# Where the norm's last step, the weight splits and the first products of an attention kernel run during its prologue

## The chip, the cores and the metric

The kernel runs on one core of one Trainium2 chip. The metric is the device time of one execution in microseconds (us), the median of three runs. TensorE is called PE, VectorE DVE, ScalarE ACT, GpSimd POOL and SyncE SP.

## The reference

For each of 16 batches of 256 tokens with 128 features the kernel computes, in float32:

```python
xn = (x - mean(x)) / sqrt(var(x) + 1e-5)                  # over the 128 features
q, k, v = split(einsum('bse,ehd->bshd', xn, qkv_w) + qkv_b)   # 16 heads of 64
probs = softmax(causal_mask(q @ k.T / sqrt(64)))
attn = einsum('bqhd,hde->bqe', probs @ v, out_w) + out_b
prev = xn shifted by one token (zeros first)
xr, xk = mu_r * xn + (1 - mu_r) * prev, mu_k * xn + (1 - mu_k) * prev
ffn = sigmoid(xr @ W_r.T) * (square(relu(xk @ W_k.T)) @ W_v.T)
out = x + attn + ffn
```

## The kernel before, in words

**Steps.** A batch is worked in four steps (`s.t` 0 to 3) of four heads each. Every engine has a hand-written function `step_work(s)`, and `run` (L227) calls it for the steps -4 to 3 of the first turn (`START` is -4), for a loop over batches 1 to 14, and for the last turn. Steps with negative numbers are the prologue: only the work for batch 0 that lies "one batch ahead" exists in them. Nothing else orders the work: each engine runs its own list in the order written, and waits on semaphores.

**PE** in a step (L436): the scores of two pairs of heads (`score_pair`, L388), side jobs 0 and 1, the transposes of the step before's probabilities (`turn_head`, L402) for heads 0 and 1, side job 2, the transposes of heads 2 and 3, side job 3, then the output projection (L414) of three steps back and probabilities times v (L432) of two steps back. The side jobs (`JOBS`, L31) are the products for q and k of one pair of heads ("qk"), for v of four heads ("v"), the transposes of the normed input ("xT", L347) and the mixing layer's products. They write two banks in turn, `ps_side0` and `ps_side1`, and a job waits until ACT or DVE has emptied the bank from the job before.

**Split products.** The q, k and v products keep float32 precision by three products (`split_product`, L330): high parts, and each high part with the other operand's low part. The high part of a weight is a rounding copy (`upper_weights`, L467, on ACT), the low part a subtraction (`lower_weights`, L544, on DVE). The weights come in three loads, `CHUNKS`: heads 0 to 3, 4 to 7, 8 to 15 (called chunks 0, 1 and 2 here). Heads 0 to 3 are multiplied in step -1, heads 4 to 7 in step 0 (with v of heads 0 to 7), and chunk 2 is needed first by job ("qk", 4) in step 1. Before, ACT does chunks 0 and 1 at the end of step -4, ahead of the first input's copies, and chunk 2 at the end of step -1; DVE does its parts at the ends of steps -3, -2 and 0.

**The norm** of the next batch runs in the steps with `s.t` 1. DVE computes mean and variance (L602, L608). POOL computes `rstd` (L303, L306), subtracts the mean (L308) and multiplies (L312). PE transposes the result in the next step (L347), ACT copies it out as `xnT` and as its high part (L494, L495), DVE subtracts for the low part (L620), and then the products can start. POOL makes `x_step` of `xnT` (L320) for the mixing layer.

**POOL** otherwise builds the constants (L274 to L286) and normalises the probabilities of heads 1 and 3 (`norm_head`, L289); DVE does heads 0 and 2. **ACT** exponentiates (L507), copies q and k with their bias (L482), v (L487), and one head's turned probabilities; before its first side job it waits for four small loads (`small_in`: qkv_b, mu_r, mu_k, out_b). **SP** issues the loads: x of batch 0, the three chunks, w_r, w_k, w_v, out_w, then x of batch 1 as soon as `xn` is done.

Of the kernel before, what the change touches and what calls it, by code (L numbers as in the profile page):

```python
# [5 lines left out]
ALU = mybir.AluOpType  # L6
ACT = mybir.ActivationFunctionType
F32 = mybir.dt.float32
F32R = mybir.dt.float32r

P = 128
# [14 lines left out]
GROUP_COLS = GROUP * D  # L26
PAIRS_PER = GROUP // 2
START, LAST = -4, 2 * STEPS - 1

# [76 lines left out]
def build(nc, x, xT, qkv_w, qkv_b, out_w, out_b, w_r, w_k, w_v, mu_r, mu_k, outT):  # L106
    with ExitStack() as ctx:
# [29 lines left out]
        rstd = sb("rstd", [P, QB])  # L137
        centred = sb("centred", [P, QB, E])
        xn = sb("xn", [P, QB, E])
# [35 lines left out]
        consts_ready = sem("consts_ready")  # L175
        hi_ready = sem("hi_ready")
        weights_split = sem("weights_split")
        v_bias_done = sem("v_bias_done")
# [5 lines left out]
        rstd_done = sem("rstd_done")  # L184
        centred_done = sem("centred_done")
        xn_done = sem("xn_done")
# [86 lines left out]
        def _(pool):  # L273
# [13 lines left out]
            pool.wait_ge(consts_ready, CONSTS)  # L287

            def norm_head(s, k):  # L289
                if s.batch():  # L290
                    wait(pool, inv_done, s.heads(k))
                    for b, cols in enumerate(BLOCK_COLS):
                        block_probs = probs[:, s.t % 2, k, cols]
                        width = cols.stop - cols.start
                        last = pool.tensor_tensor(block_probs, block_probs,  # L295
                                                  inv_total[:, k, b:b + 1].to_broadcast([P, width]), ALU.mult)
                    last.then_inc(norm_pool, 1)

            def step_work(s):
                norm_head(s.back(1), 3)  # L300
                if s.t == 1 and s.batch(1):
                    wait(pool, mean_done, s.count(1, 2))
                    pool.tensor_tensor(var_eps[:], mean_var[:, :, 1], eps[:], ALU.add).then_inc(var_done, 1)  # L303
                    wait(pool, var_done, s.count(1, 2))
                    wait(pool, xn_done, s.count(1, 1))
                    pool.tensor_tensor(rstd[:], var_eps[:], rsqrt_exp[:], ALU.pow).then_inc(rstd_done, 1)  # L306
                    wait(pool, side_done["xT"], s.count(1, 1))
                    pool.tensor_tensor(centred[:], x_in[:], mean_var[:, :, 0:1].to_broadcast([P, QB, E]),  # L308
                                       ALU.subtract).then_inc(centred_done, 1)
                    wait(pool, rstd_done, s.count(1, 2))  # L310
                    wait(pool, centred_done, s.count(1, 2))
                    pool.tensor_tensor(xn[:], centred[:], rstd[:, :, None].to_broadcast([P, QB, E]),  # L312
                                       ALU.mult).then_inc(xn_done, 1)
                if s.t == 2 and s.batch():
                    wait(pool, relu_done, s.count(1, 1))
                    pool.tensor_tensor(k_act[:], k_relu[:], k_relu[:], ALU.mult).then_inc(k_act_done, 1)
                if s.t == 3 and s.batch(1):
# [3 lines left out]
                                       ALU.subtract).then_inc(step_done, 1)  # L321
                norm_head(s, 1)

            run(pool, step_work)

        @block.tensor
        def _(pe):
            pe.wait_ge(consts_ready, CONSTS)

            def split_product(out, weights, acts):  # L330
# [5 lines left out]
            def side_work(s, i):  # L336
# [11 lines left out]
                elif kind == "qk":  # L348
                    if s.number() is not None and s.number() < STEPS:
                        pe.wait_ge(weights_split, 3 * chunk_of(2 * what[0]) + 2)  # L350
                    wait(pe, xnT_split, s.count(1, 1 + s.ahead(i)))
# [4 lines left out]
                elif kind == "v":  # L356
                    group = what[0]
                    if s.number() is not None and s.number() < STEPS:
                        pe.wait_ge(weights_split, 3 * chunk_of((group + 1) * GROUP - 1) + 3)
                    wait(pe, xnT_split, s.count(1, 1))  # L360
# [100 lines left out]
        def _(act):  # L461
# [5 lines left out]
            def upper_weights(c):  # L467
                heads = CHUNKS[c]
                act.wait_ge(qkv_w_in[c], 16)
                for n, w in enumerate((wq, wk, wv)):  # L470
                    act.copy(w[0][:, heads, :], wqkv[:, heads, n * D:(n + 1) * D]).then_inc(hi_ready, 1)

# [46 lines left out]
            def step_work(s):  # L519
# [13 lines left out]
                if s.number() == START:  # L533
                    upper_weights(0)
                    upper_weights(1)
                    act.wait_ge(small_in, 16 * SMALL_LOADS)
                if s.number() == -1:
                    upper_weights(2)

# [3 lines left out]
        def _(dve):  # L543
            def lower_weights(c):  # L544
                heads = CHUNKS[c]
                for n, w in enumerate((wq, wk, wv)):
                    dve.wait_ge(hi_ready, 3 * c + n + 1)
                    dve.tensor_tensor(w[1][:, heads, :], wqkv[:, heads, n * D:(n + 1) * D],
                                      w[0][:, heads, :].bitcast(F32), ALU.subtract).then_inc(weights_split, 1)

# [65 lines left out]

            def late_work(s):
                if s.t == 2 and s.batch(1):
                    wait(dve, xnT_hi_done, s.count(1, 2))
# [8 lines left out]
            def step_work(s):  # L628
# [18 lines left out]
                if s.number() == -2:  # L647
                    lower_weights(1)
                    dve.wait_ge(small_in, 16 * SMALL_LOADS)
                    dve.wait_ge(consts_ready, CONSTS)  # L650
                if s.number() == 0:
                    lower_weights(2)
                if s.number() == 1:
# [28 lines left out]
```

## Time and profile before

| what | value |
|---|---|
| median of 3 runs | 534.93 us (534.83 to 535.2) |
| the profiled execution's own time | 535.16 us |
| its span, first to last instruction | 533.4 us |
| mean granted TensorE clock | 0.999 |
| PE busy | 516.6 us (97%) |
| ACT busy | 436.9 us (82%) |
| DVE busy | 381.1 us (71%) |
| POOL busy | 178.6 us (33%) |

A share of busy time is a mean over the whole span, prologue, steady loop and end together; matmuls are pipelined and their ends modelled. In the timeline the columns are start in us from the span's first instruction, busy us, engine, line, operation, output and inputs, shape, count, and in brackets the idle time before it and what ended it.

### The profile page before, as it was taken

The page shows a single profiled execution, that of the slowest core. Times are in us where ns is not written, and L with a number is a line of the kernel's source. Part 1 is how long each engine was busy: PE and PEld are TensorE (multiplying, and loading weights), DVE is VectorE, ACT ScalarE, POOL GpSimd, SP SyncE. Part 2 cuts the span into 40 slices and gives each one's busy share as a digit, 9 for nine tenths or more (in the row PEclk, how much of TensorE's full clock was granted, in tenths as well). Part 3 has the DMA queues.
Part 4 walks back from the last instruction along what each step waited for, and adds up shares of the span by engine and source line. Part 5 has one row for each costly group of instructions (what it writes and reads, how often), then busy time and mean ns, then how long its engine had stood idle before and what let it go on. Part 6 is the DMA issues. An engine that isn't in the chain of part 4 may idle for free.

```text
span 533.4 us, 16170 instructions
## 1 busy us (share of the span) xinstructions
PE 516.6 (97%) x4368; PEld 435.7 (82%) x4368; DVE 381.1 (71%) x2170; ACT 436.9 (82%) x1546; POOL 178.6 (33%) x365
## 2 busy tenths in 40 slices
PE   3899999999999999999999999999999999999996
PEld 2788888888888888888888888888888888888874
DVE  2867776876867867776876867867786776877772
ACT  3888888888878988888888878888887988978981
POOL 3242423324342332423324342332423323343221
PEclk9999999999999999999999999999999999999999
DMA  6000010000000000000000001001010000000000
GB/s 203 2 11 1 2 31 0 19 11 0 30 0 30 0 0 30 0 30 0 23 7 0 30 0 30 0 0 30 0 30 0 28 2 0 30 0 20 2 12 20
DMA packets 11455, 8.78 MB, mean 16 GB/s; under 512 B 1456, under 2 KB 11056, under 8 KB 11440
## 3 DMA queue, kind: packets, MB, share of 16 engines
q1 hardware_dynamic: 10864, 8.59, 5.4%
q8 instruction: 7, 0.11, 0.1%
q10 hardware_dynamic: 576, 0.01, 0.1%
q14 instruction: 8, 0.07, 0.0%
HBM read 6.50 MB, written 2.10 MB: 16 GB/s over the span
## 4 chain that ended last, share of the span: by engine, by line
PE 91%; ACT 3%; DVE 2%; issue 2%; DMA 1%; POOL 0%; SPq 0%; POOLq 0%; DVEq 0%; ACTq 0%
PE ps_side L333 27%; PE ps_head L388 17%; PE ps_attn L432 17%; PE ps_head L402 15%; PE ps_out L414 10%; PE ps_side L371 2%; ACT probs L507 1%; PE ps_side L375 1%; PE ps_side L372 1%; DMA wqkv<-qkv_w 1%; PE ps_side L347 1%; ACT qk L482 1%; DVE scores L558 1%; PE ps_out L452 0%; POOL probs L295 0%
## 5 line engine op out<-in xcount | busy, mean ns | idle before, releaser
L507 ACT ACTIVATE probs<-scores,neg_top 128x128 f32<-128x128 f32 (+1 forms) x512 | 229.7, 455 | 66.3 <-DVE neg_top L558 66.3
L295 POOL TENSOR_TENSOR probs<-probs,inv_total 128x128 f32<-128x128 f32 (+1 forms) x256 | 125.6, 512 | 312.4 <-DVE inv_total L568 312.4
L558 DVE CUSTOM_DVE_ANT_0 scores<-ps_head,mask 128x128 f32<-128x128 f32 (+1 forms) x512 | 153.0, 353 | 71.0 <-issue 71.0
L482 ACT ACTIVATE qk<-ps_side,bias 128x256 f32<-128x256 f32 x256 | 105.0, 461 | 2.9 <-PE ps_side L333 2.9
L402 PE MATMUL ps_head<-ident,probs 128*128 128x128 f32 x768 | 105.0, 272 | 0.8 <-POOL probs L295 0.5
L584 DVE COPY probsT<-ps_head 128x384 f32<-128x384 f32 x192 | 99.8, 547 | 6.7 <-PE ps_head L402 5.0
L388 PE MATMUL ps_head<-qk 64*128 64x256 f32 (+1 forms) x1024 | 101.4, 337 | 0.0
L507 ACT ACTIVATION_READ_ACCUMULATOR probs<-scores,neg_top 128x1 f32 x512 | 101.1, 198 | 0.0
L432 PE MATMUL ps_attn<-probsT,v 128*64 128x256 f32 (+1 forms) x1024 | 97.4, 332 | 0.0
L388 PEld LDWEIGHTS ps_head<-qk 64*128 64x128 f32 x1024 | 83.4, 187 | 16.6 <-issue 10.7
L432 PEld LDWEIGHTS ps_attn<-probsT,v 128*64 128x64 f32 x1024 | 63.4, 136 | 39.6 <-DVE probsT L584 15.3
L402 PEld LDWEIGHTS ps_head<-ident,probs 128*128 128x128 f32 x768 | 87.3, 140 | 3.3 <-issue 0.9
L575 DVE TENSOR_SCALAR probs<-probs,inv_total 128x128 f32<-128x128 f32 (+1 forms) x256 | 75.8, 338 | 1.2
L414 PE MATMUL ps_out<-attnT,wo 128*128 128x256 f32 x256 | 66.0, 380 | 1.4 <-ACT attnT L523 1.4
L523 ACT COPY attnT<-ps_attn 128x512 f32<-128x512 f32 x64 | 38.0, 593 | 17.9 <-PE ps_attn L432 17.3
L414 PEld LDWEIGHTS ps_out<-attnT,wo 128*128 128x128 f32 x256 | 44.8, 190 | 6.0 <-ACT attnT L523 1.9
L333 PE MATMUL ps_side<-xnT_hi,wq_hi 128*128 128x256 f32 x128 | 42.7, 334 | 3.3 <-DVE xnT_lo L620 2.9
L333 PE MATMUL ps_side<-wv_hi,xnT_hi 128*128 128x256 f32 x128 | 42.0, 328 | 1.7 <-ACT qk L482 1.7
L568 DVE RECIPROCAL inv_total<-total 128x2 f32<-128x2 f32 x256 | 40.5, 158 | 3.1 <-ACT probs L507 1.5
L558 DVE DVE_READ_ACCUMULATOR2_ANT neg_top<- 128x1 f32 x512 | 42.7, 83 | 0.0
L487 ACT COPY v<-ps_side 128x512 f32<-128x512 f32 x64 | 37.9, 592 | 0.0
L333 PE MATMUL ps_side<-xnT_lo,wk_hi 128*128 128x256 f32 x128 | 36.4, 284 | 0.0
(65 smaller groups left out, 687.1 us busy)
## 6 DMA issues: line engine op xcount, KB each, us to landing
x_in<-x SPq DMA_DIRECT2D x16, 128.0 KB, 2.2
x_res<-xT SPq DMA_DIRECT2D x16, 128.0 KB, 2.2
outT<-y SPq DMA_DIRECT2D x16, 128.0 KB, 1.8
wqkv<-qkv_w SPq DMA_DIRECT2D x2, 384.0 KB, 4.8
wqkv<-qkv_w SPq DMA_DIRECT2D x1, 768.0 KB, 7.1
wo<-out_w SPq DMA_DIRECT2D x1, 512.0 KB, 7.5
mix_wr<-w_r SPq DMA_DIRECT2D x1, 64.0 KB, 6.6
mix_wk<-w_k SPq DMA_DIRECT2D x1, 64.0 KB, 6.4
```

The lines of the kernel that those rows point to most:

```text
L295: last = pool.tensor_tensor(block_probs, block_probs, inv_total[:, k, b:b + 1].to_broadcast([P, width]), ALU.mult)
L333: mm = pe.matmul(out, weights[a], acts[b], start=(n == 0), stop=(n == len(parts) - 1))
L388: mm = pe.matmul(ps_head[2 * j + n][:, cols], qk[at, pair, b * P:(b + 1) * P], qk[at, pair, TOKENS:TOKENS + (b + 1) * P], start=True, stop ...
L402: mm = pe.transpose(ps_head[k][:, cols], probs[:, u.t % 2, k, cols], ident[:])
L414: mm = pe.matmul(ps_out[:, 0:TOKENS], wo[:, PAIRS_PER * u.t + j, :], attnT[:, u.t % 2, j, :], start=(u.t == 0 and j == 0), stop=(u.t == ST ...
L432: mm = pe.matmul(ps_attn[at, queries], v[:, b, h * D:(h + 1) * D], probsT[:, u.t % 2, 2 * j + n, cols], start=(b == 0), stop=(b == QB - 1))
L482: last = act.activation(qk[:, p, cols], out[:, cols], ACT.Identity, bias=bias[:, n, p:p + 1])
L507: last = act.activation(probs[:, s.t % 2, k, cols], scores[:, k, cols], ACT.Exp, bias=neg_top[:, k, b:b + 1], scale=-1.0, accum_out=total[ ...
L558: last = dve.tensor_tensor_reduce(scores[:, k, cols], ps_head[k][:, cols], mask[:, cols], -D ** -0.5, HIGHEST, ALU.add, ALU.min, neg_top[: ...
L568: dve.reciprocal(inv_total[:, k, :], total[:, k, :]).then_inc(inv_done, 1)
L575: last = dve.tensor_scalar(block_probs, block_probs, inv_total[:, k, b:b + 1], None, ALU.mult)
L584: dve.tensor_copy(probsT[:, u.t % 2, k, :], ps_head[k][:, 0:CAUSAL]).then_inc(probsT_dve, 1)
```

## The change

DVE, instead of POOL, ends the norm: one two-operation instruction per 128 tokens takes the place of POOL's subtraction and multiplication. ACT's copies of chunk 1 move behind the first input's copies (end of step -2), and its wait for the small loads is then directly behind chunk 0. Chunk 2 is split, high and low parts, wholly on POOL at the end of step -1. The semaphores of the splits become one per chunk. PE multiplies the identity by itself ten times, into a bank that nothing reads then, ahead of its first transposes.

```diff
+WARM_UP = 10
...
-        centred = sb("centred", [P, QB, E])
...
-        hi_ready = sem("hi_ready")
-        weights_split = sem("weights_split")
+        hi_ready = [sem(f"hi_ready{n}") for n in range(len(CHUNKS))]
+        weights_split = [sem(f"weights_split{n}") for n in range(len(CHUNKS))]
...
@@ POOL @@
+            def split_weights(c):
+                heads = CHUNKS[c]
+                pool.wait_ge(qkv_w_in[c], 16)
+                for n, w in enumerate((wq, wk, wv)):
+                    pool.tensor_copy(w[0][:, heads, :], wqkv[:, heads, n * D:(n + 1) * D]).then_inc(hi_ready[c], 1)
+                for n, w in enumerate((wq, wk, wv)):
+                    pool.wait_ge(hi_ready[c], n + 1)
+                    pool.tensor_tensor(w[1][:, heads, :], wqkv[:, heads, n * D:(n + 1) * D],
+                                       w[0][:, heads, :].bitcast(F32), ALU.subtract).then_inc(weights_split[c], 1)
...
                     pool.tensor_tensor(rstd[:], var_eps[:], rsqrt_exp[:], ALU.pow).then_inc(rstd_done, 1)
-                    wait(pool, side_done["xT"], s.count(1, 1))
-                    pool.tensor_tensor(centred[:], x_in[:], mean_var[:, :, 0:1].to_broadcast([P, QB, E]),
-                                       ALU.subtract).then_inc(centred_done, 1)
-                    wait(pool, rstd_done, s.count(1, 2))
-                    wait(pool, centred_done, s.count(1, 2))
-                    pool.tensor_tensor(xn[:], centred[:], rstd[:, :, None].to_broadcast([P, QB, E]),
-                                       ALU.mult).then_inc(xn_done, 1)
...
                 norm_head(s, 1)
+                if s.number() == -1:
+                    split_weights(len(CHUNKS) - 1)
...
@@ PE @@
             pe.wait_ge(consts_ready, CONSTS)
+            for _ in range(WARM_UP):
+                pe.matmul(ps_attn[:, 0:P], ident[:], ident[:], start=True, stop=True)
...
-                        pe.wait_ge(weights_split, 3 * chunk_of(2 * what[0]) + 2)
+                        pe.wait_ge(weights_split[chunk_of(2 * what[0])], 2)
...
-                        pe.wait_ge(weights_split, 3 * chunk_of((group + 1) * GROUP - 1) + 3)
+                        pe.wait_ge(weights_split[chunk_of((group + 1) * GROUP - 1)], 3)
...
@@ ACT, end of step_work @@
                 if s.number() == START:
                     upper_weights(0)
+                    act.wait_ge(small_in, 16 * SMALL_LOADS)
+                if s.number() == -2:
                     upper_weights(1)
-                    act.wait_ge(small_in, 16 * SMALL_LOADS)
-                if s.number() == -1:
-                    upper_weights(2)
...
@@ DVE @@
             def late_work(s):
+                if s.t == 1 and s.batch(1):
+                    wait(dve, rstd_done, s.count(1, 2))
+                    wait(dve, side_done["xT"], s.count(1, 1))
+                    for b in range(QB):
+                        last = dve.tensor_scalar(xn[:, b, :], x_in[:, b, :], mean_var[:, b, 0:1], rstd[:, b:b + 1],
+                                                 ALU.subtract, ALU.mult)
+                    last.then_inc(xn_done, 1)
...
-                if s.number() == 0:
-                    lower_weights(2)
```

## Rows read from the trace of the kernel before

**Rows 1.** The page: its first line and part 1.

```profile
span 533.4 us, 16170 instructions
PE 516.6 (97%) x4368; PEld 435.7 (82%) x4368; DVE 381.1 (71%) x2170; ACT 436.9 (82%) x1546; POOL 178.6 (33%) x365
```

**Rows 2.** The page, part 4: the chain that ended last, shares by engine.

```profile
PE 91%; ACT 3%; DVE 2%; issue 2%; DMA 1%; POOL 0%; SPq 0%; POOLq 0%; DVEq 0%; ACTq 0%
```

**Rows 3.** Busy time by stretch: from:to, us, PE, PEld, DVE, ACT, POOL, clock, DMA, GB/s.

```profile
111.30:145.20 33.90, 33.90 (x289) 28.77 (x289) 25.49 (x143) 28.96 (x104) 11.08 (x23) 1.00 0.04 12
```

**Rows 4.** Timeline, constants and the first norm.

```profile
1.95 0.55 POOL L284 TENSOR_SCALAR_AFFINE_SELECT mask<-mask 128x128 f32<-128x128 f32 x2
...
4.31 0.70 POOL L306 TENSOR_TENSOR rstd<-var_eps,rsqrt_exp 128x2 f32<-128x2 f32 x1
...
4.97 0.61 POOL L308 TENSOR_TENSOR centred<-x_in,mean_var 128x256 f32<-128x256 f32 x1
...
5.73 0.74 POOL L312 TENSOR_TENSOR xn<-centred,rstd 128x256 f32<-128x256 f32 x1
...
6.62 0.66 PE L347 MATMUL ps_side<-ident,xn 128*128 128x128 f32 x2 [6.62 <-POOL xn L312]
```

**Rows 5.** Timeline, from the transposed input to the first product.

```profile
7.45 0.40 ACT L471 CAST wq_hi<-wqkv 128x256 fp32r<-128x256 f32 x1 [1.30 <-DMA wqkv<-qkv_w]
...
8.37 0.36 ACT L494 COPY xnT<-ps_side 128x256 f32<-128x256 f32 x1
...
9.04 0.66 DVE L620 TENSOR_TENSOR xnT_lo<-xnT,xnT_hi 128x256 fp32r<-128x256 f32 x1 [1.95 <-ACT xnT_hi L495]
...
9.85 0.55 PE L333 MATMUL ps_side<-xnT_hi,wq_hi 128*128 128x256 f32 x1 [2.58 <-DVE xnT_lo L620]
```

**Rows 6.** Timeline, DMA issues of the chunks and of the last small load.

```profile
1.25 1.42 SPq L250 DMA_DIRECT2D wqkv<-qkv_w  x3
...
2.17 0.45 ACTq L465 DMA_DIRECT2D bo<-out_b  x1
```

**Rows 7.** DMA issues by line: count, size, us from issue to landing.

```profile
wqkv<-qkv_w SPq DMA_DIRECT2D x1, 768.0 KB, 7.1
...
bo<-out_b ACTq DMA_DIRECT2D x1, 0.5 KB, 5.4
```

**Rows 8.** Timeline of PE, steps 0 to 2.

```profile
12.68 1.99 PE L388 MATMUL ps_head<-qk 64*128 64x256 f32 x16
14.59 0.38 PE L333 MATMUL ps_side<-xnT_hi,wq_hi 128*128 128x256 f32 x1
...
15.99 0.28 PE L333 MATMUL ps_side<-xnT_hi,wk_lo 128*128 128x256 f32 x1
...
19.34 1.58 PE L388 MATMUL ps_head<-qk 64*128 64x256 f32 x16
...
26.77 1.84 PE L452 MATMUL ps_out<-bias,wo 128*128 128x1 f32 x16
28.55 1.58 PE L388 MATMUL ps_head<-qk 64*128 64x256 f32 x16
```

**Rows 9.** Timeline of ACT, the first exponential of steps 0, 1 and 2.

```profile
15.06 0.41 ACT L507 ACTIVATE probs<-scores,neg_top 128x128 f32<-128x128 f32 x1
...
22.44 0.41 ACT L507 ACTIVATE probs<-scores,neg_top 128x128 f32<-128x128 f32 x1 [1.35 <-DVE neg_top L558]
...
30.20 0.40 ACT L507 ACTIVATE probs<-scores,neg_top 128x128 f32<-128x128 f32 x1 [1.30 <-DVE neg_top L558]
```

**Rows 10.** Timeline of DVE, steps 0 and 1, and a step of the loop.

```profile
17.48 0.55 DVE L575 TENSOR_SCALAR probs<-probs,inv_total 128x128 f32<-128x128 f32 x2
...
19.95 0.69 DVE L548 TENSOR_TENSOR wq_lo<-wqkv,wq_hi 128x512 fp32r<-128x512 f32 x1
...
61.46 0.28 DVE L558 CUSTOM_DVE_ANT_0 scores<-ps_head,mask 128x128 f32<-128x128 f32 x1 [2.39 <-issue]
```

**Rows 11.** Groups of POOL instructions by form: busy us, mean ns.

```profile
L275 POOL MEMSET mask<- 128x384 f32 x1 | 0.4, 423 | 0.0
```

More of the change, by code:

```diff
@@ L184, in build @@
         rstd_done = sem("rstd_done")
-        centred_done = sem("centred_done")
         xn_done = sem("xn_done")
@@ L470, in upper_weights @@
                 for n, w in enumerate((wq, wk, wv)):
-                    act.copy(w[0][:, heads, :], wqkv[:, heads, n * D:(n + 1) * D]).then_inc(hi_ready, 1)
+                    act.copy(w[0][:, heads, :], wqkv[:, heads, n * D:(n + 1) * D]).then_inc(hi_ready[c], 1)
             def side_work(s, i):
@@ L546, in lower_weights @@
                 for n, w in enumerate((wq, wk, wv)):
-                    dve.wait_ge(hi_ready, 3 * c + n + 1)
+                    dve.wait_ge(hi_ready[c], n + 1)
                     dve.tensor_tensor(w[1][:, heads, :], wqkv[:, heads, n * D:(n + 1) * D],
-                                      w[0][:, heads, :].bitcast(F32), ALU.subtract).then_inc(weights_split, 1)
+                                      w[0][:, heads, :].bitcast(F32), ALU.subtract).then_inc(weights_split[c], 1)
             def top_head(s, k):
```

## The prediction, made before the changed kernel was run

> **What bounds the kernel now.** I read the page first. PE is busy for 516.6 of 533.4 us [rows 1], and the chain that ended last is PE's for 91% [rows 2]. The view by stretches tells more than the mean: in a stretch inside the loop PE is busy for 33.90 of 33.90 us [rows 3], so there nothing but PE's own work counts, and a start that comes earlier by some time ends the kernel earlier by the same time. Then I read the timeline from 0 to about 40 us, engine by engine. It shows three kinds of loss in the prologue. (a) PE's first product starts at 9.85 [rows 5], 3.2 us after the transposes start [rows 4]. (b) The twelve products of step -1 take 9.85 to 12.68, 2.83 us; twelve of the same form in step 0 start at 14.59 to 15.99, some 1.5 us in all [rows 5, 8]. The clock column says 1.00 in every stretch [rows 3], but the spacing shows 256 columns in 0.21 to 0.24 us first and in 0.13 later, that is the levels of 1.2 and 2.4 GHz; before the low level PE had done only two transposes, before the high one some 3 us of dense products. (c) In steps 0 and 1 PE waits for ACT and DVE: the steps start at 12.68, 19.34 and 28.55, with ACT's first exponentials 2.4, 3.1 and 1.65 us behind those starts [rows 8, 9]; in step 1 DVE was still at three subtractions of chunk 2, 0.69 us each from 19.95 on [rows 10]. The profiled execution took 535.16 us, 1.8 more than its span and 0.2 more than the median; I work out differences in the span and take them off the median.
>
> **The norm's end on DVE.** rstd ends at 4.31 + 0.70 = 5.01. POOL's two instructions then bring xn at 6.47, and PE starts at 6.62 [rows 4]. DVE's two, each 128x128, are no longer than its pair of 128x128 and 128x256, 0.55 [rows 10]: xn stands at about 5.6, 0.85 earlier. DVE is free there: its first subtraction for chunk 0 started only at about 5.6 in any case, since ACT copied first, and it queues right behind. SP's next instruction, the load of the second x, is issued 0.85 earlier, behind the same weight loads; batch 1 wants it many microseconds later. In the loop DVE gets up to 0.55 us more per batch and waits for rstd ahead of the normalisation of head 2; it still sits idle for 2.39 us ahead of the next step's scores [rows 10], and POOL loses 1.2 us per batch. Cost in the loop: nothing. Should that cover fail entirely, it would be 15 x 0.55 = 8 us.
>
> **The products on a constant.** PE may start when POOL's constants are there, 2.50 [rows 4], so about 2.6. A float32 product by 128x128 weights goes as two records: the eight of L452 make 16 records from 26.77 to 28.47, 0.106 us each at the high level [rows 8], so 0.213 at the low one. Two transposes took 0.66 us at the low level [rows 4], which fits 0.21 plus a tail. Ten products are 20 records: 2.1 us (all at the high level) to 4.3 us (all at the low one), end at 4.7 to 6.9. I take the low level for most of them, end at 6.5 to 6.9. So xn's gain of 0.85 us is spent: the transposes start where they did, at 6.6 to 6.9, and end at 7.0 to 7.6.
>
> **Chunk 1 behind the first input.** Before, ACT's three copies of chunk 1, held until 7.45 by its load, kept the copy of xnT until 8.37 although the transposes ended at 7.28 [rows 4, 5]. Now the copy needs the transposes and the four small loads, whose wait is now ahead of it: the last is issued at 2.17 and lands 5.4 later, 7.57 [rows 6, 7]. So xnT's copy starts at 7.6, 0.77 earlier, whatever of xn and warm-up stays below 7.6. From this copy to the first product it was 9.85 - 8.37 = 1.48 us [rows 5]: the first product starts at 9.1. Chunk 1's copies follow xnT's on ACT, to about 9.2, and DVE's subtractions to about 10; PE asks for them at 12.3. Nothing waits.
>
> **The clock of step -1.** If the high level has come by 9.1, the twelve products take 1.5 instead of 2.83 us. The scores of step 0 then wait for ACT's copy of q and k of the first pair, not for PE: half of the products (0.75 and 0.2 of tail) and the copy (0.8) put them at 10.85. They started at 12.68: 1.8 us gained. Their own low-level part goes too: the first exponential came 2.38 us behind them, in step 2 only 1.65 [rows 8, 9]; I take 1.8, at 12.65 instead of 15.06.
>
> **Chunk 2 on POOL.** From the first exponential of step 0 to the scores of step 1 it was 19.34 - 15.06 = 4.28 us, ACT's own row of work, which stays: 16.93. ACT's three copies of chunk 2 were hidden or were not, that is within the 15.06. In step 1 DVE's three subtractions go, some 1.9 us from 19.95, and the exponential comes 1.65 to 1.9 us behind the scores instead of 3.10: at 18.7 instead of 22.44. From there to the scores of step 2 it was 28.55 - 22.44 = 6.11, again work that stays: 24.8 instead of 28.55. Step 2 follows as before. Sum: 3.75 us, of which 0.8 from the earlier first product, 1.1 from its faster clock up to the scores, 0.6 from the scores' clock, and 1.3 from DVE's subtractions.
>
> What POOL must do: chunk 2 is issued some 0.9 us behind chunk 0 and lands 7.1 later, about 9.3 [rows 6, 7]; x_step is done by then. Three copies and three subtractions of 128x512. A subtraction of 128x256 took 0.61, and another two-input pass 0.74 beside DVE [rows 4], so 1.2 to 1.5 each; the trace has no copy on POOL: from 0.56 (the memset of 384 columns at 0.42, scaled [rows 11]) to 1.5. Sum 5.3 to 9.0, at the very least 6 x 0.56 = 3.4; I take 6.3, nearest to the subtraction's row for three and between for three, end at 15.7. PE wants five of the six at 16.93 + 1.5 = 18.4, and then the probabilities of head 1, which queue behind them on POOL (1.0), at about 20.2. Even 9.0 gives 18.3 and 19.3. Nothing waits, with 0.9 us to spare at the worst end.
>
> The trace shows DVE and POOL slowing one another: DVE's subtraction of 256 columns took 0.66 at 9.04, when POOL was at x_step, and one of 512 columns 0.69 with POOL idle; POOL's 0.61 became 0.74 while DVE subtracted [rows 4, 5, 10]. The Trainium skill (SBUF — State Buffer, Who interferes with whom) says that a DVE instruction with two SBUF inputs and a GpSimd instruction that reads SBUF exclude each other for the whole instruction. That speaks against this change. By that rule each of DVE's three subtractions of chunk 1 and two mixing instructions could wait for one whole POOL instruction, and POOL for them. With 1.3 us for each wait, chunk 1's second part would be ready at about 12.3 instead of 10, just when PE asks, and POOL would end at about 18. By rule or by rows alone the sum stays within 0.3 us.
>
> **Rivals.**
> (1) The clock is not up at 9.1: the constant's products end at 6.9, and PE then stands for about 1.5 us until the first product. For it: before, 0.66 us of transposes and a pause of 2.6 us left the products at the low level [rows 4, 5]. Against it: 4.3 us of dense work is more than the 3 us that sufficed from 9.85 on. The Trainium skill (TensorE: Matmul & The Clock Gate, What's actually happening) has the low clock as the state at rest, which activity lifts. Price: the first product at 9.1, step 0 at 11.9, first exponential at 14.3 (2.38 behind), step 1 at 18.6, its exponential at 20.35, step 2 at 26.45. Gain 2.1, median 532.8.
> (2) The constant's products last longer, because weights and stream don't overlap: 20 x 0.43 = 8.6 us, transposes at 11.2, first product at 13.1 but at the high level. That is 4 us later than in the forecast, and the gain is gone: 534.9, no change. L452, where the weights change each time at 0.106, speaks against it.
> (3) POOL is the new bound, and the kernel gets slower. Place: job ("qk", 4) and then the transposes of head 1 in step 1. Six instructions of t each from 9.35, and 1.0 for the head: the transposes wait from t = 1.65 on, and the whole 3.75 us is eaten at t = 2.3. At t = 2.4, twice the subtraction's row, the head is ready at 24.8, 4.6 us late: 535.8. For it: POOL has no copy, no 32-bit rounding output and no 512-column form in the trace, and it and DVE share. Against it: the rows put t at 0.6 to 1.5.
> (4) The gain is given back in the loop by DVE's 0.55 us per batch. Against it the 2.39 us of idle time in each step. Up to 8 us slower, but only where DVE is late, which no PE row of the loop shows.
>
> **How the numbers follow.** Forecast 0.6: 534.93 - 3.75 = 531.2, own range 530.5 to 532.0. Rival 1 0.22, at 532.8. Rival 2 0.05, rival 3 0.05, rival 4 0.02, and 0.06 for a gain smaller than any of these by unseen waits. The range from 530.5 to 533.4 holds the first two and their blends. A difference of 0.2% (1.1 us) is about what a measurement of this kernel can tell from none. Faster by more: 0.87; within: 0.07; slower: 0.06.
>
> **What would show it.** Right: twenty records of the constant from 2.6 to under 6.9; xnT's copy at 7.6 with the small loads as its releaser; first product at 9.1 and the next 0.12 behind it; step starts at 10.85, 16.9 and 24.8; no idle time of PE that POOL ends; loop rows unchanged. Wrong: products at 9.1 with 0.21 between them (rival 1), transposes after 7 (rival 2), PE waiting for weights from POOL or head 1 in step 1 (rival 3), PE idle in the loop (rival 4).

## The result, and the profile after

The changed kernel took 532.06 us (median of 6, 531.25 to 534.53), the kernel before 535.05 beside it: 3.0 us less, ratio 0.995, interval 0.9928 to 0.9971. The forecast was 3.75 less, from 534.93 to 531.2, range 530.5 to 533.4. Sign and range held. Two later measurements on other chips gave 1.6 and 2.3 us, and the six times above already spread over 3.3 us where the kernel before stays within 1.1 beside them (1.4 to 2.1 in the later measurements). That spread is the more interesting part.

The page of the changed kernel, its first line and part 1 (compare [rows 1]), and the stretch inside the loop, columns as in [rows 3]:

```profile
span 529.8 us, 16208 instructions
PE 518.7 (98%) x4388; PEld 438.5 (83%) x4388; DVE 380.9 (72%) x2199; ACT 434.8 (82%) x1543; POOL 164.5 (31%) x339
...
111.30:145.20 33.90, 33.90 (x296) 28.48 (x296) 23.62 (x138) 28.60 (x102) 9.79 (x20) 1.00 0.04 12
```

Inside the loop PE has no gap, as before. From the scores of step 4 to those of the last step that has any it was 471.10 us before (43.52 to 514.62) and 470.86 after (40.25 to 511.11); over all fourteen profiles of this study it lies between 470.86 and 471.16. So every difference below arises in the first 44 us.

The timeline of the changed kernel, from the constant's products to step 2; compare [rows 4, 5, 8, 9, 10]:

```profile
2.54 4.64 PE L335 MATMUL ps_attn<-ident 128*128 128x128 f32 x20 [2.54 <-POOL mask L284]
...
5.06 0.60 DVE L628 TENSOR_SCALAR xn<-x_in,mean_var,rstd 128x128 f32<-128x128 f32 x2 [1.16 <-POOL rstd L316]
...
6.97 0.64 PE L354 MATMUL ps_side<-ident,xn 128*128 128x128 f32 x2
8.07 0.37 ACT L501 COPY xnT<-ps_side 128x256 f32<-128x256 f32 x1 [1.87 <-DMA bo<-out_b]
...
8.74 0.66 DVE L633 TENSOR_TENSOR xnT_lo<-xnT,xnT_hi 128x256 fp32r<-128x256 f32 x1 [2.03 <-ACT xnT_hi L502]
...
9.55 0.36 PE L340 MATMUL ps_side<-xnT_hi,wq_hi 128*128 128x256 f32 x1 [1.95 <-DVE xnT_lo L633]
...
9.75 0.28 PE L340 MATMUL ps_side<-xnT_lo,wq_hi 128*128 128x256 f32 x1
...
9.95 0.61 POOL L293 CAST wq_hi<-wqkv 128x512 fp32r<-128x512 f32 x1 [0.82 <-DMA wqkv<-qkv_w]
...
11.42 1.65 PE L395 MATMUL ps_head<-qk 64*128 64x256 f32 x16 [0.23 <-ACT qk L489]
...
14.32 1.27 POOL L296 TENSOR_TENSOR wv_lo<-wqkv,wv_hi 128x512 fp32r<-128x512 f32 x1
...
14.83 1.43 DVE L602 SCALAR_TENSOR_TENSOR x_mix<-x_step,mu,xnT 128x256 f32<-128x256 f32 x2
...
25.27 1.58 PE L395 MATMUL ps_head<-qk 64*128 64x256 f32 x16
```

To be seen: the input is ready at 5.66 but PE is at the constant until 6.97, so the transposes start 0.35 later than before. ACT then waits for the last small load until 8.07. The products from 9.55 on are 0.12 us apart, the 2.4 GHz level, where they were 0.21. Step 2 starts at 25.27 instead of 28.55: 3.28 of the 3.6 us by which the span shrank.

The start of the steps in all profiles (scores, PE), with the copy of xnT, the first product and PE's idle time before it, and the gain of the medians over the kernel before, measured beside it on the same chip. Rows with the same figure in brackets come from one chip; between chips only the gains are compared. The labels stand in the headings below.

| kernel | xnT copied | first product | PE idle before it | step 0 | step 1 | step 2 | median (before), gain |
|---|---|---|---|---|---|---|---|
| before | 8.37 | 9.85 | 2.58 | 12.68 | 19.34 | 28.55 | 0 |
| changed | 8.07 | 9.55 | 1.95 | 11.42 | 17.52 | 25.27 | 532.06 (535.05), 3.0 |
| after_again | 8.46 | 9.95 | 3.16 | 12.78 | 20.22 | 27.97 | 534.66 (536.28), 1.6 |
| no_warm | 8.22 | 9.71 | 2.98 | 12.53 | 18.99 | 26.75 | 534.83 (536.28), 1.5 |
| chunk2_back | 8.43 | 9.91 | 2.95 | 12.74 | 19.39 | 28.60 | 536.20 (536.28), 0.1 |
| small_late | 7.65 | 9.13 | 1.52 | 11.08 | 17.18 | 25.37 | 531.29 (536.28), 5.0 |
| fill6 | 8.35 | 9.84 | 1.74 | 11.71 | 17.82 | 25.58 | 533.20 (536.50), 3.3 |
| small_late_no_warm | 6.59 | 8.08 | 1.52 | 10.91 | 18.08 | 25.84 | 531.79 (536.50), 4.7 |
| small_late_norm_back | 7.02 | 8.51 | 1.52 | 10.45 | 16.54 | 24.96 | 531.01 (536.50), 5.5 |
| small_late_fill4 | 7.39 | 8.88 | 0.63 | 10.82 | 16.92 | 24.85 | 531.33 (536.50), 5.2 |
| small_late_mix_early | 6.65 | 8.13 | 1.52 | 10.08 | 16.07 | 24.12 | 530.46 (536.34), 5.9 |
| small_late_chunk2_back | 7.17 | 8.66 | 1.52 | 10.60 | 16.99 | 26.18 | 532.60 (536.34), 3.7 |
| before_warm | 8.53 | 10.02 | 2.41 | 11.90 | 19.25 | 28.44 | 536.12 (536.34), 0.2 |
| after_third | 8.05 | 9.54 | 1.93 | 11.41 | 18.71 | 26.46 | 534.09 (536.34), 2.3 |

### The profile page after: what moved, and what is told of

The parts are those of the page before. It is cut to its first block, busy times and chain, and to the rows that moved or that the text cites. A ratio compares the mean times of both kernels' runs of the same rounds, so it can differ in the third digit from the quotient of the medians.

```text
span 529.8 us, 16208 instructions
## 1 busy us (share of the span) xinstructions
PE 518.7 (98%) x4388; PEld 438.5 (83%) x4388; DVE 380.9 (72%) x2199; ACT 434.8 (82%) x1543; POOL 164.5 (31%) x339
## 4 chain that ended last, share of the span: by engine, by line
PE 92%; ACT 2%; DVE 2%; issue 1%; DMA 1%; POOL 0%; ACTq 0%; POOLq 0%; DVEq 0%
PE ps_side L340 28%; PE ps_head L395 17%; PE ps_attn L439 17%; PE ps_head L409 15%; PE ps_out L421 10%; PE ps_side L378 2%; PE ps_side L382 1%; PE ps_side L379 1%; DMA bo<-out_b 1%; ACT probs L514 1%; PE ps_side L354 1%; ACT qk L489 1%; DVE scores L564 1%; PE ps_out L459 0%; POOL probs L305 0%
## 5 line engine op out<-in xcount | busy, mean ns | idle before, releaser
L581 DVE TENSOR_SCALAR probs<-probs,inv_total 128x128 f32<-128x128 f32 (+1 forms) x256 | 69.8, 316 | 0.7
```

Source lines behind the costliest of these rows:

```text
L581: last = dve.tensor_scalar(block_probs, block_probs, inv_total[:, k, b:b + 1], None, ALU.mult)
```

## The experiments

**The changed kernel again (after_again).** No edit.

> The changed kernel once more, on this chip, as the measure for the other three. Its six runs so far spread from 531.25 to 534.53, where the kernel before spreads by 1.1 us. Theory A: the spread is TensorE's clock, which in some executions is up at the first product (spacing of the products 0.12 us, 531 to 532 us) and in others is not (0.21 us, 533 to 534.5 us); then the profile's spacing and the profiled execution's time belong together, and again some of the times lie beyond 533. Rival B: the spread is the landing of the last small load, which held the copy of xnT until 8.07 in the profile; then the spacing is 0.12 always, and that copy's start moves with the time.

Measured: 534.66 us (534.04 to 535.38) against 536.28, ratio 0.997 (0.9959 to 0.998). Its timeline, and PE's busy time by stretch (from:to, length, PE busy, clock, DMA share, GB/s):

```profile
6.42 0.38 PE L354 MATMUL ps_side<-ident,xn 128*128 128x128 f32 x2
...
8.46 0.37 ACT L501 COPY xnT<-ps_side 128x256 f32<-128x256 f32 x1 [2.16 <-DMA bo<-out_b]
...
9.95 0.55 PE L340 MATMUL ps_side<-xnT_hi,wq_hi 128*128 128x256 f32 x1 [3.16 <-DVE xnT_lo L633]
...
10.30 0.41 PE L340 MATMUL ps_side<-xnT_lo,wq_hi 128*128 128x256 f32 x1
...
12.78 2.93 PE L395 MATMUL ps_head<-qk 64*128 64x256 f32 x16
...
6.50:9.50 3.00, 0.30 (x3) 0.95 0.92 334
9.50:10.90 1.40, 0.95 (x4) 0.50 1.18 318
...
12.50:14.00 1.50, 1.50 (x8) 0.50 0.03 8
14.00:15.50 1.50, 1.50 (x14) 0.50 0.00 0
```

Here the clock had come up inside the constant's products: the two transposes take 0.38 us instead of 0.64. PE then stood still for 3.16 us, and the clock fell: 0.50 in the records from 9.2, still within the pause, to 16.0, products 0.21 us apart. It came back only inside step 0, whose scores took 2.93 us instead of 1.65. So the products on the constant, which are to bring the high level, can also bring its loss at a worse moment: without them (no_warm) the scores took 1.94. The fall is shown: of the eight executions' mean granted clocks six are below 0.999 (0.992 to 0.997), where the kernel before never goes below 0.999 in twenty. That the fall makes the time, as theory A has it, is not: the two executions with a mean clock of 1.0 took 534.67 and 534.66 us, as long as the median of all. Rival B isn't out: the copy of xnT also came 0.4 later than in the first profile.

**No products on the constant (no_warm).**

```diff
-WARM_UP = 10
+WARM_UP = 0
```

> The changed kernel without the ten products on the constant. My theory (they buy only the clock of step -1 and the start of step 0): transposes at about 5.75, the copy of xnT still at about 8.07 behind the small loads, first product at 9.55 as before but with 0.21 us between products: 1.2 to 1.9 us slower than the changed kernel in the executions where that has its clock, at 533.0 to 533.5, and no wider than the kernel before. Rival: the products delayed the input and the clock was worth less than that: equal or faster.

Measured: 534.83 us (533.36 to 535.36) against 534.66 for the changed kernel beside it. The rival held on this chip: the products bought nothing.

```profile
6.07 0.66 PE L354 MATMUL ps_side<-ident,xn 128*128 128x128 f32 x2 [6.07 <-DVE xn L628]
...
8.22 0.37 ACT L501 COPY xnT<-ps_side 128x256 f32<-128x256 f32 x1 [1.45 <-DMA bo<-out_b]
...
9.71 0.55 PE L340 MATMUL ps_side<-xnT_hi,wq_hi 128*128 128x256 f32 x1 [2.98 <-DVE xnT_lo L633]
```

The input is through at 6.73 and waits 1.5 us for a load of 512 bytes. Against my theory the times spread by 2.0 us though all clocks are at least 0.998. What spreads them wasn't profiled.

**Chunk 2 split where it was (chunk2_back).**

```diff
-                if s.number() == -1:
-                    split_weights(len(CHUNKS) - 1)
...
+                if s.number() == -1:
+                    upper_weights(2)
...
+                if s.number() == 0:
+                    lower_weights(2)
```

> The changed kernel with the third chunk split where it was before, by ScalarE at the end of step -1 and VectorE at the end of step 0. My theory: ScalarE's three copies (1.55 us) now fall into 12.1 to 13.65, where it otherwise waits until 13.26, so the first exponential is about 0.4 late, and VectorE's three subtractions (1.9 us) delay the exponential of step 1 by 1.3 to 1.7: in sum 1.3 to 2.1 us slower than the changed kernel. Rival (the split on GpSimd brings nothing, as PE's own work hides it): within 0.3 us.

Measured: 536.20 us (534.76 to 536.92) against 534.66 for the changed kernel beside it, 1.5 slower, as the theory has it, and no faster than the kernel before (ratio 0.9999, 0.999 to 1.0008). The place:

```profile
19.39 1.58 PE L393 MATMUL ps_head<-qk 64*128 64x256 f32 x16
...
28.60 1.58 PE L393 MATMUL ps_head<-qk 64*128 64x256 f32 x16
```

From step 1 to step 2 it took 9.21 us, as in the kernel before, against 7.75. On this chip that was all that the change gained. The clock fell here too, at 9.6 in a pause of 2.95 us, as it did in most executions of both kernels. In the two profiles it was back at 13.0 here and at 16.0 in after_again, so that they lie only 0.5 us apart (534.76 to 534.24).

**The wait for the small loads behind chunk 1's copies (small_late).**

```diff
                 if s.number() == START:
                     upper_weights(0)
-                    act.wait_ge(small_in, 16 * SMALL_LOADS)
                 if s.number() == -2:
                     upper_weights(1)
+                    act.wait_ge(small_in, 16 * SMALL_LOADS)
```

> The changed kernel with ScalarE's wait for the four small loads moved behind the copies of the second chunk. In the profile ScalarE waited for the last small load until 8.07, and the transposes ended at about 7.6. My theory: the copy of xnT starts at about 7.6, every later step about 0.4 earlier, 0.4 us faster than the changed kernel (531.2 to 531.7). Rival: the transposes themselves were what ended last, no difference; other rival: PE's clock isn't up when the first product comes earlier, then up to 1 us slower.

Measured: 531.29 us (530.75 to 532.35), ratio 0.9909 (0.9895 to 0.9922): 3.4 us under the changed kernel beside it, eight times what I expected (the 531.2 to 531.7 of the expectation started from the first chip's times).

```profile
6.98 0.63 PE L354 MATMUL ps_side<-ident,xn 128*128 128x128 f32 x2
7.65 0.37 ACT L501 COPY xnT<-ps_side 128x256 f32<-128x256 f32 x1 [1.43 <-PE ps_side L354]
...
9.13 0.36 PE L340 MATMUL ps_side<-xnT_hi,wq_hi 128*128 128x256 f32 x1 [1.52 <-DVE xnT_lo L633]
...
14.49 2.25 DVE L602 SCALAR_TENSOR_TENSOR x_mix<-x_step,mu,xnT 128x256 f32<-128x256 f32 x2
...
15.00 1.46 POOL L296 TENSOR_TENSOR wv_lo<-wqkv,wv_hi 128x512 fp32r<-128x512 f32 x1
```

The copy is now released by PE and comes 0.8 us earlier than beside it. The pause of PE is 1.5 us and of fixed length, since it is only the two copies and DVE's subtraction, and the clock stays up: 1.0 in four of five executions, 0.999 in one. 0.8 us is the wait itself in the profiles; the other executions have no profile. Most of the rest of the 3.4 is probably not the clock's fall: the same move of the wait in the kernel without the products on the constant (no_warm to small_late_no_warm, on two chips, no mean clock below 0.998) raises the gain from 1.5 to 4.7, by 3.2 us. A later landing of the load in the executions without a profile fits this: in the seven kernels with the wait in front of the copy the profiled execution is 0.4 to 1.5 us faster than its kernel's median, in the six with the wait behind it 0.2 faster to 0.5 slower. No trace shows that landing. A new loss shows as well: the mixing instructions took 2.25 us instead of 0.88, and step 2 starts no earlier than in the first profile of the changed kernel, 25.37 to 25.27.

**More products in the pause (fill6).** Six products on the constant behind the transposes of step -2.

```diff
                 side_work(s, 3)
+                if s.number() == -2:
+                    for _ in range(6):
+                        pe.matmul(ps_attn[:, 0:P], ident[:], ident[:], start=True, stop=True)
```

> The changed kernel with six more products on the constant directly behind the transposes of the first input, that is inside PE's pause before the first real product. Theory A (the pause lets the clock fall in some executions: in the second profile of the changed kernel the transposes ran at the high level, PE stood still for 3.2 us, and the products from 9.95 on were 0.21 us apart): with twelve more records, 1.3 us at the high level and 2.6 at the low one, the pause is 0.5 to 1.9 us, the products are 0.12 apart in nearly all executions, the mean granted clock is 1.0 in all, and the time is 2 to 3 us under that of the second measurement (there 1.6 under the kernel before, here 4 to 5). Rival B (the landing of the small loads makes the spread, the clock isn't at fault): no gain, 1.6 under the kernel before.

Measured: 533.20 us (531.92 to 534.51) against 536.50, gain 3.3: between theory A (4 to 5) and rival B (1.6).

```profile
6.59 1.50 PE L457 MATMUL ps_attn<-ident 128*128 128x128 f32 x12
...
8.35 0.37 ACT L504 COPY xnT<-ps_side 128x256 f32<-128x256 f32 x1 [2.35 <-DMA bo<-out_b]
...
9.84 0.36 PE L340 MATMUL ps_side<-xnT_hi,wq_hi 128*128 128x256 f32 x1 [1.74 <-DVE xnT_lo L636]
```

With the pause shortened to 1.74 us and the same late copy of xnT the clock held in four of five executions; the fifth (534.51) has 0.995. So the fall is rarer: one execution of five, against 12 of 19 in the changed kernel's three measurements. What that is worth in time isn't shown: the changed kernel wasn't measured on this chip, and its gains on the others, 1.6, 2.3 and 3.0, reach almost to this 3.3. The load's part is shown here: small_late_fill4, on the same chip, also with the clock held but not waiting for the load, took 531.33, 1.9 us less.

**small_late without the constant's products.** On top of small_late:

```diff
-WARM_UP = 10
+WARM_UP = 0
```

> The changed kernel with ScalarE's wait for the small loads behind the second chunk's copies, and without the products on the constant. Theory A: the input comes through early (transposes at about 5.8, the first product at about 8.0 instead of 9.1), but all of step -1 runs at the low level, 0.21 between products: scores of step 0 at about 11.1, where small_late had 11.08, their own first half slow by 0.5: time 0.3 to 1.0 us over small_late, 4 to 4.7 under the kernel before. So the wait for the small loads, and not the constant's products, would be what the change lacks most. Rival (small_late won by its clock alone): 2 to 3 us over small_late.

Measured: 531.79 us (531.37 to 532.3), ratio 0.9907 (0.9892 to 0.9922), 4.7 under the kernel before. The theory held.

```profile
5.90 0.66 PE L354 MATMUL ps_side<-ident,xn 128*128 128x128 f32 x2 [5.90 <-DVE xn L628]
...
6.59 0.37 ACT L501 COPY xnT<-ps_side 128x256 f32<-128x256 f32 x1 [0.56 <-PE ps_side L354]
...
8.08 0.55 PE L340 MATMUL ps_side<-xnT_hi,wq_hi 128*128 128x256 f32 x1 [1.52 <-DVE xnT_lo L633]
...
8.43 0.42 PE L340 MATMUL ps_side<-xnT_lo,wq_hi 128*128 128x256 f32 x1
```

Low level throughout step -1, but the first product is 1 us earlier than with the constant's products. The two ways nearly cancel: the products on the constant add 0.3 us (5.0 to 4.7, on two chips), or 0.5 to 0.8 beside the two kernels with them on this chip (small_late_fill4 531.33, small_late_norm_back 531.01).

**small_late with the norm's end on POOL (small_late_norm_back).** On top of small_late:

```diff
                     pool.tensor_tensor(rstd[:], var_eps[:], rsqrt_exp[:], ALU.pow).then_inc(rstd_done, 1)
+                    wait(pool, side_done["xT"], s.count(1, 1))
+                    pool.tensor_tensor(centred[:], x_in[:], mean_var[:, :, 0:1].to_broadcast([P, QB, E]),
+                                       ALU.subtract).then_inc(centred_done, 1)
...
+                    pool.tensor_tensor(xn[:], centred[:], rstd[:, :, None].to_broadcast([P, QB, E]),
+                                       ALU.mult).then_inc(xn_done, 1)
...
-                        last = dve.tensor_scalar(xn[:, b, :], x_in[:, b, :], mean_var[:, b, 0:1], rstd[:, b:b + 1],
-                                                 ALU.subtract, ALU.mult)
```

> small_late with the norm's subtraction and multiplication back on GpSimd. Theory: xn then stands at about 6.55 instead of 5.6, but PE is busy with the constant until 6.5 to 6.9, so the transposes start where they did: within 0.3 us of small_late. In the loop GpSimd has 1.2 us more per batch and VectorE 0.6 less, PE's work hides both. Rival (the norm on VectorE is worth its 0.85 us): 0.5 to 0.9 slower than small_late.

Measured: 531.01 us (530.74 to 531.4), ratio 0.9893 (0.9878 to 0.9908), 5.5 under the kernel before; small_late had 5.0. The theory's "within 0.3" is missed by little and to the other side (beside small_late_fill4, on the same chip, it is 0.3 us less); the rival is out.

```profile
2.54 4.21 PE L344 MATMUL ps_attn<-ident 128*128 128x128 f32 x20 [2.54 <-POOL mask L286]
6.59 0.39 PE L363 MATMUL ps_side<-ident,xn 128*128 128x128 f32 x2
...
8.51 0.36 PE L349 MATMUL ps_side<-xnT_hi,wq_hi 128*128 128x256 f32 x1 [1.52 <-DVE xnT_lo L635]
```

PE comes from the constant's products to the transposes without a gap even with the late input. With these ten products in front, the norm on DVE is worth nothing.

**small_late with four products in the pause (small_late_fill4).** On top of small_late:

```diff
                 side_work(s, 3)
+                if s.number() == -2:
+                    for _ in range(4):
+                        pe.matmul(ps_attn[:, 0:P], ident[:], ident[:], start=True, stop=True)
```

> small_late with four more products on the constant behind the transposes. There the pause was only 1.5 us and the clock stayed up; four products are eight records, 0.85 us at the high level, 1.7 at the low one. Theory A: same median as small_late within 0.3 us, with less spread (small_late: 530.75 to 532.35). Rival: the clock was down in some executions of small_late too; then 0.5 us faster. If they delay the first product (low level), up to 0.3 slower.

Measured: 531.33 us (530.88 to 531.7), ratio 0.99 (0.9885 to 0.9915), 5.2 under the kernel before: theory A. All four clocks at 1.0. Where the pause is short, filling it adds nothing that can be told from small_late.

**The mixing instructions ahead of the scores in step 0 (small_late_mix_early).** On top of small_late:

```diff
+                if s.number() == 0:
+                    mix_work(s)
                 top_head(s, 0)
...
-                mix_work(s)
+                if s.number() != 0:
+                    mix_work(s)
```

> small_late, and in step 0 VectorE does the two mixing instructions ahead of the four heads of scores instead of behind them. In small_late they ran from 14.49 for 2.25 us instead of 0.88, as GpSimd split the third chunk from 10.82 to 16.5 (that chunk's load landed at 10.7); the first exponential of step 1 then waited 0.34 us for VectorE, and the start of step 2 was no earlier than in the changed kernel (25.37 to 25.27) though step 0 had started 0.34 earlier. Theory C (GpSimd's late split holds VectorE, and that is what now limits steps 0 and 1): the mixing falls into VectorE's idle time before 12.2, 0.9 to 1.6 us of it, the exponential of step 1 comes about 0.35 earlier, time 0.3 to 0.6 us under small_late, 5.3 to 5.8 us under the kernel before. Rival: ScalarE's own row of work limits; no difference from small_late (5.0 under the kernel before).

Measured: 530.46 us (530.33 to 531.03), ratio 0.9893 (0.9877 to 0.9908), 5.9 under the kernel before, a little more than the theory's 5.3 to 5.8. It is the fastest kernel of the study and beats both given ones.

```profile
9.05 0.88 DVE L602 SCALAR_TENSOR_TENSOR x_mix<-x_step,mu,xnT 128x256 f32<-128x256 f32 x2
...
24.12 1.58 PE L395 MATMUL ps_head<-qk 64*128 64x256 f32 x16
```

The mixing is back at 0.88 us. Comparing executions whose step 0 starts early, from step 0 to step 2 it took 14.04 us here (10.08 to 24.12) and 14.51 in small_late_norm_back (10.45 to 24.96), where the mixing took 2.47. That speaks for theory C: POOL ends its split at about the same time, 15.6 to 16.5 in the profiles, set by the load of chunk 2, and the earlier the steps start the more they run into it. Part of the 0.9 us over small_late is something else: in this profile the transposes started at 6.23 instead of 6.98, as the clock came up earlier in the constant's products.

**small_late with chunk 2 split where it was (small_late_chunk2_back).** The edit of chunk2_back on top of small_late:

```diff
-                if s.number() == -1:
-                    split_weights(len(CHUNKS) - 1)
...
+                if s.number() == -1:
+                    upper_weights(2)
...
+                if s.number() == 0:
+                    lower_weights(2)
```

> small_late with the third chunk split where it was before (ScalarE at the end of step -1, VectorE at the end of step 0). With the changed kernel's own wait this undoing cost 1.5 us, but there the clock went up and down between executions. Theory: without that noise 1.3 to 2.0 us over small_late, 3.0 to 3.7 under the kernel before, all of it between the scores of step 1 and of step 2. Rival (GpSimd's hold on VectorE eats part of it): 0.5 to 1.2 over small_late.

Measured: 532.60 us (532.39 to 534.02), ratio 0.9937 (0.9924 to 0.9951), 3.7 under the kernel before, so 1.3 over small_late (5.0): the theory's lower end. Step 1 to step 2 took 9.19 us (16.99 to 26.18) against 8.19 in small_late.

**Only the products on the constant (before_warm).** On the kernel before:

```diff
             pe.wait_ge(consts_ready, CONSTS)
+            for _ in range(WARM_UP):
+                pe.matmul(ps_attn[:, 0:P], ident[:], ident[:], start=True, stop=True)
```

> The kernel before with the ten products on the constant and nothing else of the change. PE's transposes start at 6.6 to 7.0 instead of 6.62, and PE then stands still until about 9.85, held by ScalarE's copies of the second chunk: 2.2 to 3.0 us. Theory A (the clock that the products raise falls again in a pause of this length, in part of the executions): between 0 and 1.5 us faster, spread of 2 us or more, median gain about 0.5. Rival (the clock holds): 1.3 us faster in all executions.

Measured: 536.12 us (534.64 to 536.5) against 536.34, ratio 0.9994 (0.9984 to 1.0003). No difference can be told: theory A's lower end, and not the rival's 1.3 in all executions. PE's busy time by stretch, columns as above:

```profile
6.50:9.50 3.00, 1.10 (x6) 1.00 0.92 341
9.50:10.90 1.40, 0.88 (x7) 1.00 1.17 313
10.90:12.50 1.60, 1.39 (x11) 0.70 0.65 168
12.50:14.00 1.50, 1.50 (x12) 0.50 0.02 6
```

All eleven executions have a mean clock of 0.994 to 0.997. In this one the products of step -1 ran at the high level after a pause of 2.41 us, and then, in the middle of dense work, the clock fell to 0.50. What step -1 gained step 0 paid back: the scores of step 0 start 0.8 us earlier than in the kernel before (11.90 to 12.68), those of step 1 0.1 (19.25 to 19.34). The time goes with the clock here: the four executions at 0.997 took 534.64 to 535.80 us, the two at 0.996 536.12 and 536.35, the five at 0.994 536.11 to 536.50.

**The changed kernel a third time (after_third).** No edit.

> The changed kernel a third time, beside the other three. Theory A: its gain over the kernel before again lies between the first measurement (3.0 us) and the second (1.6 us), with a spread of over 1 us; the profile shows either products 0.12 us apart (then its own time is 2.5 to 4 us under the kernel before) or 0.21 apart (0.5 to 2 us under it). Rival B: spacing and time don't belong together.

Measured: 534.09 us (532.87 to 535.26) against 536.34, ratio 0.9963 (0.995 to 0.9977); all five clocks below 0.999. Columns as above, and the scores of step 0 from the timeline:

```profile
9.50:10.90 1.40, 1.36 (x11) 1.00 1.18 316
10.90:12.50 1.60, 1.47 (x9) 0.51 0.71 181
12.50:14.00 1.50, 1.50 (x14) 0.50 0.00 1
14.00:15.50 1.50, 1.50 (x14) 0.88 0.00 0
...
11.41 2.93 PE L395 MATMUL ps_head<-qk 64*128 64x256 f32 x16
```

Steps -1 and 0 start within 0.01 us of the first profile (9.54, 11.41), then the fall at about 11 costs 1.2 us until step 1 (18.71 to 17.52). The alternative that I had put, 0.12 or 0.21 between the first products, was too simple: the fall also comes later.

**All executions together.** Where PE did the products on the constant and then paused for 1.93 us or more in the profile (the changed kernel three times, chunk2_back, before_warm), 32 of 41 executions have a mean clock below 0.998. Where the pause was 1.52 us or less (small_late and the four kernels on top of it with those products), none of 22 has, nor has any execution of the kernels without the products: 44 of the kernel before in the later measurements, 11 of no_warm and small_late_no_warm. In between, fill6 (1.74) has one of five. In these kernels the fall thus takes both, the products and a long pause.

## Why the prediction was right or wrong

- **Bound, and transfer of a start to the end.** Right. The loop took the same within 0.3 us in fourteen profiles.
- **The norm on DVE.** Right that xn stands 0.8 earlier (5.66), that the constant's products spend this, and that the loop pays nothing. small_late_norm_back shows that the part is worth nothing here.
- **The constant's products.** Twenty records at 0.21 us, all at the low level, PE free at 6.97; forecast 6.5 to 6.9. In other profiles the clock came up among them, and PE was free at 6.2 (small_late_mix_early) and 6.4 (after_again).
- **The copy of xnT at 7.6.** Wrong in size. I had the last small load landing 5.4 us after its issue [rows 7]; it took 5.9 in the first profile (8.07) and 6.3 in the second (8.46). The forecast rested on one execution's landing of a load on which nothing had waited. The first product came at 9.55 instead of 9.1, and this 0.45 to 0.6 stays in every later step (11.42 to 10.85, 17.52 to 16.93, 25.27 to 24.8).
- **The clock of step -1.** This step failed in part. I asked only whether the clock was up at the first product. In the first profile it was and stayed, as forecast, in the second it had come up early and fallen in the pause, in the third it fell after it. Rival 1's price (2.1 us gain; 1.6 and 2.3 were measured) comes near by luck: in the second profile it was not a rise that fails to come, but one that is lost again, and not all that is missing on that chip is the fall, since its executions at a mean clock of 1.0 took no less. The Trainium skill (TensorE: Matmul & The Clock Gate, HAM oscillation — how this bites in real kernels) describes this mechanism, a clock thrown back by a wait for data; by it I should have priced the pause and not only the burst. The second profile agrees with it: 0.50 in the records from 9.2 on, within the pause of 3.16 us.
- **Chunk 2 on POOL.** Right in size: 1.3 expected, 1.5 and 1.3 measured by undoing it. POOL's copies took 0.61 to 0.81 us, its subtractions 1.26 to 1.29, end at 15.6; rival 3 is out. That the forecast said 15.7 is luck: the load landed at 9.9 instead of 9.3, and the six instructions took 5.6 us instead of 6.3.
- **DVE and POOL on one another.** Mis-sized for the mixing: 1.43 instead of 0.88 in the first profile, which its slack hid, but 2.25 once the wait ahead was gone. In small_late the two took 0.84 and 1.49 us instead of 0.44 each. Each ended 0.28 us behind one of POOL's subtractions (15.33 behind 15.05, 16.74 behind 16.46), and the second of these took 1.46 itself instead of 1.27. So both were held, but together for 1.4 us, about one POOL instruction and not two: each waited for what was left of the instruction that POOL was at. The rule of the Trainium skill (SBUF — State Buffer, Who interferes with whom), that such a DVE instruction and one of GpSimd that reads SBUF contend for a shared port under an exclusive lock, fits that; the prediction's whole POOL instruction for each is its upper bound.
- **Rivals 2 and 4** are out: 0.21 a record, and an unchanged loop. (Rival 2's own sum, 4 us over 531.2, gives 535.2 and not 534.9.)

In the first profile the steps start as forecast, later by the load's 0.5 to 0.6 us, and five of the six executions have a mean clock of 0.999 or 1.0. That the median came as near as 3.0 is in part luck: on the two other chips, where the clock mostly fell and the load may have landed later, the same kernel gained 1.6 and 2.3 us of the forecast 3.75. One of the first six executions took 534.53 at a mean clock of 1.0; a late load, or a clock that never came up (which the records also show as 1.00), would fit, but it has no profile.

## What to carry to other kernels

Products that only lift the clock are worth something only if the first real product follows soon and surely: look at what PE waits for between the two and remove that wait first; here moving one wait by a few lines brought 3.4 us on a chip where the ten products brought none. A wait moved ahead of the critical work must be priced by the latest landing, not by a landing on which nobody waited. Work moved to GpSimd can still hold VectorE's two-input instructions (2.25 us instead of 0.88 for the mixing); put those ahead of it.

## What the runs showed of the hardware

- The granted clock's column says 1.00 in the first low stretch of an execution (products 0.21 us apart in the kernel before), and 0.50 only after a fall from the high level. Only the spacing of products shows both.
- The clock fell to 0.50 within pauses of PE of 3.16 and 2.95 us; after pauses of 2.41 and 1.93 us it fell too, but 1.5 and 1.4 us into dense products; after 1.95 and 1.74 us it held in the profiled executions, and after 1.52 in all four profiles in which it had come up. What decides between 1.93 and 1.95 isn't shown.
- Loads of 4 bytes per partition, issued at 2.17 beside the weights' loads, landed 5.4 to 6.9 us later over the fourteen profiles; one on which nothing waits tells little of the next.
- Two VectorE instructions with two SBUF inputs took 0.88 us alone and 1.43 to 2.47 beside GpSimd's subtractions of 1.3 us, one of which was stretched to 1.46.
- Left open: what spreads no_warm's times by 2 us at a full mean clock, and how the 3.4 us between the changed kernel and small_late divide. The kernels without the constant's products (3.2 us by the same move) point to the wait for most of it, of which the profiles show only 0.8; that the load lands later in executions without a profile is not shown.
